# The feed-forward down projection in two 64-column tiles

### What is the reference?

```python
x = x + jnp.tanh(g_xattn[0]) * _L0_xattn_ref(_layernorm(x), ctx_1024, Wq, bq, Wkv, bkv, Wo, bo)
x = x + jnp.tanh(g_ffn[0]) * _L0_ffn_ref(_layernorm(x), gate_W, gate_b, wi_W, wi_b, wo_W, wo_b, lora_A, lora_B)

def _L0_ffn_ref(x, ...):
    top1 = jnp.argmax(jax.nn.softmax(x @ gate_W.T + gate_b, axis=-1), axis=-1)
    base = jnp.einsum('bsd,fd->bsf', x, wi_W) + wi_b
    out = jnp.zeros_like(x)
    for i in range(8):
        lora = jnp.einsum('bsr,fr->bsf', jnp.einsum('bsd,rd->bsr', x, lora_A[i]), lora_B[i])
        inter = jax.nn.relu(base + lora)                                # 512 hidden channels
        expert_out = jnp.einsum('bsf,df->bsd', inter, wo_W) + wo_b      # the down projection
        out = out + (top1 == i)[..., None] * expert_out
    return out
```

### Which lines change?

Each product of the down projection becomes two, each with 64 of the block's 128 tokens as weights in one half of the array's columns; all 128 columns of the output weight move past both. The two write the two halves of the partitions of the same PSUM region. The number of products goes from 256 to 512.

```diff
                 for f in range(NF):
-                    last = pe.matmul(ps[:, p * P:(p + 1) * P], hid[:, f, p * P:(p + 1) * P], wot[:, f, :],
-                                     start=(f == 0), stop=(f == NF - 1))
+                    for h in range(2):
+                        last = pe.matmul(ps[64 * h:64 * h + 64, p * P:(p + 1) * P],
+                                         hid[:, f, p * P + 64 * h:p * P + 64 * h + 64], wot[:, f, :],
+                                         start=(f == 0), stop=(f == NF - 1))
                 if p == NP - 1:
                     last.then_inc(down_done, 1)
```

### What does the profiler show before the change?

The page is one execution under the profiler, slowest core; times in us unless marked ns, Lnnn a source line. Parts: engine busy times, 40 slices in busy tenths (PEclk is TensorE's granted clock), DMA queues, the critical chain, the costliest instruction groups (busy, mean ns, idle before and its releaser), DMA issues.

```text
span 400.2 us, 18479 instructions
## 1 busy us (share of the span) xinstructions
PE 378.1 (94%) x8016; PEld 271.0 (68%) x8016; DVE 303.6 (76%) x734; ACT 291.4 (73%) x537; POOL 87.3 (22%) x108
## 2 busy tenths in 40 slices
PE   3689899999999999999999999999999999999885
PEld 3266658677675868667686867768686776758564
DVE  4668987868799697879978787987878797694720
ACT  3787968688777778778777877877687887866432
POOL 7012504013131302213130311313031132111110
PEclk9899999999999999999999999999999999999999
DMA  6411111102020110102011110302011000100001
GB/s 185 76 54 31 29 29 29 54 29 58 2 84 2 31 54 28 57 2 84 2 55 28 29 57 2 84 2 60 24 29 30 9 25 2 29 2 30 3 10 44
DMA packets 31775, 14.79 MB, mean 37 GB/s; under 512 B 5792, under 2 KB 31567, under 8 KB 31695
## 3 DMA queue, kind: packets, MB, share of 16 engines
q1 hardware_dynamic: 31248, 13.40, 11.9%
q10 hardware_dynamic: 446, 0.20, 0.2%
HBM read 9.41 MB, written 4.19 MB: 34 GB/s over the span
## 4 chain that ended last, share of the span: by engine, by line
PE 91%; ACT 2%; DVE 2%; issue 2%; DMA 1%; ACTq 1%; DVEq 0%
PE bank L1202 14%; PE bank L1183 14%; PE bank L1130 9%; PE s_ps L1116 7%; PE bank L1135 7%; PE bank L1145 5%; PE bank L1071 5%; PE bank L1060 4%; PE bank L1052 4%; PE s_ps L1109 4%; PE bank L1164 4%; PE bank L1190 3%; PE s_ps L1085 3%; PE bank L1035 2%; PE bank L1154 2%; PE bank L1043 2%
## 5 line engine op out<-in xcount | busy, mean ns | idle before, releaser
L392 POOL TENSOR_TENSOR rstd<-var,half_power 128x4 f32<-128x4 f32 x32 | 34.1, 1067 | 270.6 <-DVE var L732 268.8
L539 ACT ACTIVATE pf<-s_ps 128x512 f32<-128x512 f32 x128 | 69.5, 596 | 20.8 <-PE s_ps L1116 19.3
L763 DVE TENSOR_REDUCE mx<-s_ps 128x32 bf16<-128x2048 f32 x32 | 73.4, 2293 | 2.1 <-PE s_ps L1085 2.1
L770 DVE RECIPROCAL linv<-bank 128x128 f32<-128x128 f32 x64 | 61.2, 956 | 15.0 <-PE bank L1135 14.1
L1202 PEld LDWEIGHTS bank<-wot,hid 128*128 128x128 f32 x512 | 60.5, 192 | 11.2 <-issue 10.4
L1183 PE MATMUL bank<-x2nT,wit 128*128 128x512 f32 x128 | 66.5, 601 | 0.0
L1202 PE MATMUL bank<-wot,hid 128*128 128x128 f32 x512 | 63.4, 277 | 2.6 <-ACT hid L559 1.6
L559 ACT ACTIVATE hid<-bank,biasc 128x512 f32<-128x512 f32 x64 | 42.4, 686 | 24.1 <-PE bank L1190 23.8
L504 ACT ACTIVATE qm<-bank,bqm,masks 128x512 f32<-128x512 f32 x64 | 46.6, 786 | 0.4 <-PE bank L1052 0.4
L1130 PEld LDWEIGHTS bank<-pf,vb 128*32 128x32 f32 x2048 | 31.8, 109 | 20.1 <-issue 17.1
L848 DVE TENSOR_TENSOR ot<-bank,x1b 128x512 f32<-128x512 f32 x16 | 11.1, 692 | 43.9 <-PE bank L1202 43.9
(11 more groups left out here) (99 smaller groups left out, 586.4 us busy)
## 6 DMA issues: line engine op xcount, KB each, us to landing
xt<-in_x SPq DMA_DIRECT2D x16, 256.0 KB, 3.0
ct<-in_ctx SPq DMA_DIRECT2D x16, 256.0 KB, 3.4
out<-ot SPq DMA_DIRECT2D x16, 256.0 KB, 3.9
wirows<-in_L_ffn_wi_W SPq DMA_DIRECT2D x1, 256.0 KB
worows<-in_L_ffn_wo_W SPq DMA_DIRECT2D x1, 256.0 KB
wkv<-in_L_xattn_Wkv ACTq DMA_DIRECT2D x1, 128.0 KB, 4.6
wq<-in_L_xattn_Wq ACTq DMA_DIRECT2D x1, 64.0 KB, 3.7
wonat<-in_L_xattn_Wo SPq DMA_DIRECT2D x1, 64.0 KB, 4.2
```

Of the source, the lines that this page charges most:

```text
L539: act.activation(pf[:, p, :, b].rearrange("k g j q -> k g (j q)"), s_ps[:, :, b * J * S:(b + 1) * J * S], ACT.Exp, scale=SCALE).then_inc(( ...
L763: dve.tensor_reduce(mx[:, :, :].rearrange("q j (g r) -> q g r j", g=GH)[:, :, 2 * m:2 * m + 2, :], s_ps[:, :, :].rearrange("q g (r j k) -> ...
L770: dve.reciprocal(linv[:, p, :], ps[:, P:2 * P]).then_inc(linv_ready[p], 1)
```

### How long did it take before?

| what | value |
|---|---|
| time, median of 3 (lowest, highest) | 404.08 us (403.25, 405.87) |
| time of the profiled execution | 401.99 us |
| its span in the profile | 400.2 us |
| granted TensorE clock, mean | 0.996 |
| matmul instructions, busy share of TensorE | 8016, 94% |
| VectorE, ScalarE busy | 76%, 73% |

### What was expected?

TensorE was taken to bound the kernel. Per group, 0.15 + 0.1 us for changes of form less 0.1 us saved by pairs gives 0.15 us, 2.4 us over 16: 406.4 us, range 402.5 to 412.5.

### What happened to the run time?

The kernel now needs 1.5% more time.

| what | before | after |
|---|---|---|
| time, median (lowest, highest), 4 runs each | 403.66 us (402.78, 405.87) | 410.06 us (408.08, 410.67) |
| ratio, 95% interval | | 1.0147 [1.0111, 1.0183] |
| time of the profiled execution | 401.99 us | 410.67 us |
| its span in the profile | 400.2 us | 408.8 us |
| granted TensorE clock, mean | 0.996 | 0.991 |

The account below looks back on a forecast made before the run.

Parts of the forecast that it names:

- likeliest case: Whole kernel: time within 1% of the kernel before, chance 0.62; slower by over 1% had 0.33, faster by over 1% 0.05.
- TensorE's chain bounds the kernel, so every ns there counts: Where the change acts: TensorE bounds the kernel, the chain that ended last lying on it for 91% of the span.
- Two half-width matmuls stream side by side in 110 ns: Down projection: two 64-column tiles with 128 moving columns run together in 110 ns, against 113 for the instruction they replace.
- The full-width transposes behind the tiles pay for a load that can't go ahead: 0.15 us for float32, some 0.1 us for bf16: Transposes of x2 (float32) and maxima (bf16): full-width loads can't go ahead under tiles, adding 0.15 and some 0.1 us per group.
- A pair saves 3 ns, 0.1 us for each group: Down projection: each of a group's 32 instructions falls from 113 to 110 ns as a pair, 0.1 us less per group.
- The strongest way to a slower end: pairs at 122 ns: Down projection: the v pair's 12 ns surplus stays with 128 columns, 4.6 us in all; with form changes, 412.7 us.

### Why the prediction's range held and its likeliest case did not

Forecast were 406.4 us (402.5 to 412.5) and a difference within 1% as the likeliest case. Measured were 410.06 us against 403.66 us, slower by 1.5%. The main cause of the slowdown is the change between full-width products and 64-column tiles, which the new form brings into TensorE's order where all was full-width before: it makes each regular group 0.42 us longer in the chain of waits, 23.49 us in place of 23.06, which over the 14 distances from the first to the 15th is 5.9 of the 8.6 us between the two profiled spans.

- *TensorE's chain bounds the kernel, so every ns there counts.* Right. The group grew by what its four pieces grew, 0.42 us.
- *Two half-width matmuls stream side by side in 110 ns.* Right: 109 ns by the difference of a stretch of 24 pairs and one of 8, and the two of a pair start within 0.01 us of each other. With the halves put one after the other in each block, the same instructions took 426.33 us: a matmul kept its half for 0.11 us, and the other half joined only behind the fifth.
- *The full-width transposes behind the tiles pay for a load that can't go ahead: 0.15 us for float32, some 0.1 us for bf16.* Right, term by term: 0.15 and 0.11 us. With only block 3 split, the bf16 transposes ahead of it fell back to 0.22 us; with only the blocks 0 to 2 split, the float32 ones fell back to 0.44 us; with the bf16 transposes split like their neighbours, they took 0.22 us too.
- *A pair saves 3 ns, 0.1 us for each group.* This is the step that failed. 113 ns was the mean of stretches that held their own beginning; between instructions the pitch was 108 ns already, (2.68 - 0.95) / 16, and there was nothing to save. And the way into the tiles was taken as free: it costs 0.15 us where the full-width stretch began with 0.09 us, twice in a group, as the second pair starts 0.16 us behind the first and not 0.11. In place of -0.11 us the down projection came to +0.16 us, so the group's net was 0.42 us and not 0.15 us. With the transposes between them split too, block 3 lost its whole 0.14 us.
- *The strongest way to a slower end: pairs at 122 ns.* It wasn't that. The surplus was read off the v projection, 67.5 ns a pair with 64 moving columns against half of 110, from a mean that holds the stretch's own beginning as well: an estimate without the 0.15 us of the entry is (1.08 - 0.15) / 16 = 58 ns, and a pair with 128 columns took 109. Its time, 412.7 us, was near the result by another way, and as it is what set the upper end of the range, that 410.06 us fell inside is in part luck. Three times as many pairs did not cost more: the kernels with only the blocks 0 to 2 and with only block 3 split paid 0.20 and 0.21 us a group for 24 and for 8 pairs, and with full-width and split products by turns, half of the pairs, the kernel took 447.31 us.

Not settled is what lies outside the regular group: between the profiled spans 0.87 us at the start, where a weight lands later, 0.4 us from distances that are not regular, and 2.06 us in the tail, 1.7 of them for 3.4 us at half the clock; 0.68 us come back among the attention products of the last group. The clock varies between executions of the kernel before as well: one at a mean of 0.999 took 402.0 us, one at 0.992 took 404.95 us. Such terms were larger in other variants: with only the blocks 0 to 2 split the group grew by just 0.20 us, but the kernel took 413.42 us, more than with all blocks split, and with the bf16 transposes split too the group was 0.26 us shorter than in the changed kernel, while the time, 409.28 us, stayed nearly where it was. So the price of a change of form is shown in the groups, and that the whole kernel's 6.4 us are close to 16 x 0.42 us is in part chance. Whether such terms come from the longer TensorE program, its place in memory or the timing of waits against the clock wasn't tried; a kernel before with more TensorE instructions and no change of form would have told, and is missing here.

### What carries over to other kernels?

Don't ask only what a tiled matmul costs, ask what stands before and behind it: each stretch of another form costs some 0.2 to 0.35 us on TensorE's chain, so split neighbours alike or not at all. To find the pitch of matmuls, subtract a short stretch from a long one; the mean of a stretch carries its beginning, and here made a change look as if it had something to win. And a total that moves by some us needs the distance of regular groups beside it: three of the variants here had groups 0.20 to 0.26 us shorter than the changed kernel's, and none ended the 3 to 4 us ahead of it that 16 such groups are.

### What was not expected of the hardware?

- Getting into tiles has a price as getting out does, if a smaller one: a stretch of 64-column pairs begins with 0.15 us, where a full-width one behind full-width work begins with 0.06 to 0.09 us. Full-width float32 weights behind pairs begin with 0.20 us (0.42 less two matmuls of 108 ns).
- Two matmul streams of different halves overlap even where the program has eight of one half and then eight of the other: the second stream starts 0.49 us behind the first (212.22 against 211.73 us), ahead of three matmuls that stand before it in the program, and the 64 half-width instructions of a group take 5.00 us. The Trainium skill ("TensorE: Matmul & The Clock Gate", The mechanism) has matmuls start and end in strict program order. An estimate by it is 6.4 us, 64 steps of 110 ns less one for each of the six places where the halves change within the two stretches. The measurement, 5.00 us, decides, and the starts show that this order did not hold between halves.
- The half clock, 1.2 GHz for 3.4 us in the tail behind 5 us in which TensorE was busy 2.88, doubled a pair to 222 ns (3.56 us / 16). It came there in the profiled executions of the changed kernel and of the one with the blocks 0 to 2 split; in that of the kernel before, with like waits in its tail (2.91 of 5 us busy), the clock stayed at 2.4 GHz.
